# Masked queries split between two engines, and the second scores of an attention layer on four row strips

**Profiler page.** How to read it: one execution, slowest core, us unless ns; L and a number is a source line. 1 busy time by engine, 2 the same in 40 slices (tenths; PEclk the granted TensorE clock), 3 DMA queues, 4 the chain that set the end, 5 groups by cost and what they waited for, 6 DMA issues and landing times.

```text
span 550.8 us, 13823 instructions
## 1 busy us (share of the span) xinstructions
PE 455.9 (83%) x4739; PEld 361.7 (66%) x4740; DVE 354.1 (64%) x958; ACT 185.7 (34%) x392; POOL 188.3 (34%) x158
## 2 busy tenths in 40 slices
PE   4977999999999999999998977300599999999990
PEld 2845767677677766777766654300588898888880
DVE  6676686888887888888886644383245544554450
ACT  3332244262352532624425152231122333233320
POOL 5541000013040120220401202084366776676742
PEclk9998899999999999999997756555699999999995
DMA  7961000100000001000011300100133334333431
GB/s 187 374 250 72 1 1 2 36 3 15 19 0 14 19 0 33 0 15 19 0 36 52 137 19 3 33 1 10 39 60 58 61 65 67 57 61 65 67 48 15
DMA packets 20126, 27.73 MB, mean 50 GB/s; under 512 B 5594, under 2 KB 16314, under 8 KB 19970
## 3 DMA queue, kind: packets, MB, share of 16 engines
q0 software_dynamic: 8560, 9.12, 10.2%
q1 hardware_dynamic: 11106, 15.89, 8.8%
q10 hardware_dynamic: 432, 2.36, 1.1%
HBM read 19.46 MB, written 7.90 MB: 50 GB/s over the span
## 4 chain that ended last, share of the span: by engine, by line
PE 65%; DVE 14%; ACT 5%; issue 5%; DMA 4%; POOL 3%; ACTq 0%; SPq 0%; POOLq 0%; DVEq 0%
PE bank L1196 10%; PE bank L866 6%; PE bank L853 6%; PE bank L1041 5%; PE bank L959 4%; PE bank L941 4%; PE bank L926 3%; PE bank L1019 3%; PE bank L1212 3%; DVE top L1481 3%; POOL lists L742 3%; PE bank L895 3%; PE bank L1205 2%; ACT soft L572 2%; DMA out<-soft 2%
## 5 line engine op out<-in xcount | busy, mean ns | idle before, releaser
L724 POOL TENSOR_TENSOR ln_rstd<-ln_var,half 128x2 f32<-128x2 f32 x16 | 11.3, 709 | 199.3 <-DVE ln_var L1397 191.0
L765 POOL DMA_INDIRECT out<-soft x39 | 61.6, 1579 | 37.0 <-SPq L496 17.0
L1481 DVE TENSOR_REDUCE top<-bank 128x2 f32<-128x512 f32 x96 | 61.0, 684 | 14.8 <-PE bank L926 14.7
L742 POOL DMA_INDIRECT lists<-entry,place_u x32 | 45.6, 1426 | 61.3 <-DVE place_u L1471 54.0
L1634 DVE TENSOR_TENSOR tile_lo<-bank,tile_hi 128x256 fp32r<-128x256 f32 x40 | 17.0, 425 | 74.1 <-ACT tile_hi L661 74.1
L572 ACT ACTIVATE soft<-bank 128x512 f32<-128x512 f32 x96 | 49.6, 602 | 26.7 <-PE bank L947 26.6
L671 ACT ACTIVATE soft<-bank 128x384 f32<-128x384 f32 x39 | 19.2, 492 | 96.7 <-PE bank L1205 96.7
L758 POOL DMA_INDIRECT soft<-rows,soft x40 | 39.4, 984 | 26.6 <-issue 11.0
L1212 PE MATMUL bank<-w_d,soft 128*128 x234 | 44.6, 327 | 0.7 <-ACT soft L671 0.7
L1196 PE MATMUL bank<-arena,tile_hi 128*128 x156 | 40.8, 343 | 0.0
L1212 PEld LDWEIGHTS bank<-w_d,soft 128*128 128x128 f32 x234 | 39.3, 189 | 1.2 <-issue 1.2
(11 more groups left out here) (190 smaller groups left out, 984.8 us busy)
## 6 DMA issues: line engine op xcount, KB each, us to landing
w_gu<-in_w_gu SPq DMA_DIRECT2D x5, 768.0 KB
w_d<-in_w_d SPq DMA_DIRECT2D x8, 288.0 KB
w_gu<-in_w_gu ACTq DMA_DIRECT2D x3, 768.0 KB
xt<-in_xt SPq DMA_DIRECT2D x1, 1536.0 KB, 13.8
out<-xt SPq DMA_DIRECT2D x8, 192.0 KB
rows<-normed SPq DMA_DIRECT2D x8, 192.0 KB, 2.0
w_gu<-in_xc SPq DMA_DIRECT2D x1, 1344.0 KB, 11.0
w_d<-in_w SPq DMA_DIRECT2D x1, 960.0 KB, 14.9
```

Source lines behind the costliest of these rows:

```text
L742: nc.gpsimd.indirect_dma_start(list_dram, bass.IndirectOffsetOnAxis(ap=place_u[:, t, k:k + 1], axis=0), entry[:, t, k, :], None).then_inc( ...
L765: nc.gpsimd.indirect_dma_start(out, bass.IndirectOffsetOnAxis(ap=row_u[:, j:j + 1], axis=0), y[:, j % 2, :], None, compute_op=ALU.add).the ...
L1481: nc.vector.tensor_reduce(top[1][:, :, j], ps[r][:].rearrange("p (t m) -> p t m", t=BT), AX.X, ALU.max).then_inc(freed[r], 1)
```

**Old kernel.**

| What | us |
|---|---|
| median of 3 runs | 551.24 (550.81 to 551.95) |
| the profiled execution | 552.63 |
| its span in the profile | 550.8 |
| TensorE, VectorE, ScalarE, GpSimd busy | 455.9, 354.1, 185.7, 188.3 |
| one multiply of VectorE for half of the masked queries (L1489, mean of 16) | 1.73 |
| the matmuls of layer 1's weighted sum (L1041) in a steady pass, on the chain | 2.78 |

**Computes.**

```python
# layer 0: attention in 8x8 windows, 12 heads of 16, inputs group-normalised
attn = jnp.einsum('bhwnld,bhwnmd->bhwnlm', q, k) / SCALE + bias
p = jax.nn.softmax(attn, axis=-1)
o = jnp.einsum('bhwnlm,bhwnmd->bhwnld', p, v)
...
# layer 1: attention over the 256 tokens of an image, 12 heads of 16
dots = jnp.einsum('bhnd,bhmd->bhnm', q, k) * SCALE
attn = jax.nn.softmax(dots, axis=-1)
out = jnp.einsum('bhnm,bhmd->bhnd', attn, v)
...
# layer 2: 8 experts, the two best of each token
x = x + _L0_conv_ref(_gn(x), ...)
t = t + _L1_attn_ref(_ln_t(t), ...)
t = t + _L1_ffn_ref(_ln_t(t), ...)
```

**Change tried.** VectorE now makes half 0 of `q_blk` alone. Half 1 is made by ScalarE, straight from PSUM, in six activations of 96x256 with the head's mask as scale, placed after its copy of the normed tokens at the end of the pass (in the first pass, after its copy of the layer 1 weights) and ahead of the group norm of the next image. Each half has a semaphore. `scores_t_1` issues the matmuls of four heads, one on each strip, in turn, after taking all four banks; before it did so for two heads at a time.

```diff
-        s_qblk = [sem("s_qblk0")]
+        s_qblk = [sem(f"s_qblk0{c}") for c in range(KC)]
...
+                def queries_0():
+                    act.wait_ge(filled["q"], ps_.use("q", "q", HEAD) + 1)
+                    act.wait_ge(s_qblk[0], ps_.batch[HEAD] + 1)
+                    for h in range(HC):
+                        st = nc.scalar.activation(q_blk[0][0:CP, 1, h, :], ps["q"][0:CP, HW:2 * HW], ACT.Copy,
+                                                  scale=head_mask[:, h:h + 1])
+                    st.then_inc(s_qblk[1], 1)
+                    act.wait_ge(s_qblk[1], ps_.batch[HEAD] + 1)
+                    act.sem_inc(freed["q"], 1)
...
                     nc.scalar.activation(in_hi[:], ps["m"][:].rearrange("p (k t) -> p k t", k=2), ACT.Copy).then_inc(s_in_hi, 1)
+                if HEAD in on:
+                    queries_0()
                 if HEAD in on and not ps_.opening:
                     group_normed((ps_.batch[HEAD] + 1) % B)
...
                 def scores_t_1(first, last):
-                    for j0 in range(first, last, 2):
-                        both = (j0, j0 + 1)
-                        for j in both:
-                            r = RING_BANK[("st", j, 1)]
-                            take(r, ("st", j), 1)
-                        for t in range(BT):
-                            for k, part in enumerate((k_hi, k_lo)):
-                                for j in both:
...
+                    four = range(first, last)
+                    for j in four:
+                        take(RING_BANK[("st", j, 1)], ("st", j), 1)
+                    for t in range(BT):
+                        for k, part in enumerate((k_hi, k_lo)):
+                            for j in four:
+                                g, rows = strip(j)
+                                nc.tensor.matmul(ps[RING_BANK[("st", j, 1)]][:, t * HW:(t + 1) * HW],
+                                                 part[rows, g, t * P:(t + 1) * P], q_part[rows, g, :],
+                                                 start=(k == 0), stop=False, skip_group_check=True)
+                        for j in four:
...
-                        pe.wait_ge(s_qblk[0], KC * batch[0] + c + 1)
+                        pe.wait_ge(s_qblk[c], batch[0] + 1)
...
-                def queries_0(c):
-                    if c == 0:
-                        wait_filled("q", "q", HEAD)
-                    q = ps["q"][0:CP, c * HW:(c + 1) * HW]
-                    nc.vector.tensor_tensor(q_blk[0][0:CP, c], ...
+                def queries_0():
+                    wait_filled("q", "q", HEAD)
+                    q = ps["q"][0:CP, 0:HW]
+                    nc.vector.tensor_tensor(q_blk[0][0:CP, 0], ...
```

More of the change, by code:

```diff
@@ new lines, in scores_t_1 @@
+                    four = range(first, last)
+                    assert last - first == STRIPS
+                    for j in four:
[8 more added lines that the diff above has]
+                        for j in four:
+                            g, rows = strip(j)
+                            r = RING_BANK[("st", j, 1)]
+                            mm = nc.tensor.matmul(ps[r][:, t * HW:(t + 1) * HW],
+                                                  ident_b[rows, rows.start + g:rows.start + g + 1].to_broadcast([32, P]),
+                                                  shift[1][rows, :], start=False, stop=True, skip_group_check=True)
+                            if t == BT - 1:
+                                mm.then_inc(filled[r], 1)
@@ L1482, in maxima_1 @@
                                                 AX.X, ALU.max).then_inc(freed[r], 1)
-                def queries_0(c):
-                    if c == 0:
-                        wait_filled("q", "q", HEAD)
-                    q = ps["q"][0:CP, c * HW:(c + 1) * HW]
-                    nc.vector.tensor_tensor(q_blk[0][0:CP, c], q[:, None, :].to_broadcast([CP, HC, HW]),
+                def queries_0():
+                    wait_filled("q", "q", HEAD)
+                    q = ps["q"][0:CP, 0:HW]
+                    nc.vector.tensor_tensor(q_blk[0][0:CP, 0], q[:, None, :].to_broadcast([CP, HC, HW]),
                                             head_mask[:, :, None].to_broadcast([CP, HC, HW]), ALU.mult).then_inc(s_qblk[0], 1)
-                    if c == KC - 1:
-                        dve.wait_ge(s_qblk[0], KC * batch[HEAD] + KC)
-                        dve.sem_inc(freed["q"], 1)
                 if 0 in on:
@@ L1557, in run @@
                 if HEAD in on and not ps_.first:
-                    queries_0(0)
-                    queries_0(1)
+                    queries_0()
                 if 0 in on:
```

**Effect.** Slower: a run takes 1.4% more time than it did.

The changed kernel takes 559.47 us (median of 4 runs, 558.11 to 560.54) against 551.60 us (4 runs, 550.81 to 553.65): ratio 1.0136, 95% interval 1.0098 to 1.0173, so 5.4 to 9.5 us slower. The profiled execution took 558.11 us with a span of 556.3 us, 5.5 us over the span before; it is the fastest of the four, so the traces show somewhat less than the medians do.

A forecast was written before the change was run, and what follows sets the result against it. TensorE and ScalarE were taken to bound the steady pass in turn, between the attention's shifts and weighted sum. Early losses of +4.4 to +6.9 and −3 for the strips gave +1.4 to +3.9 us, about 553.8 us, range 550.9 to 556.5.

The forecast's parts named there:

- Where the loss would arise, and the stalls' length: First two passes: ScalarE's six activations, 1.7 to 3.0 us, delay the third score bank; 3.2 to 4.4 and 1.2 to 2.5 us lost.
- What these stalls cost: Opening and next pass: the waits for ScalarE's activations were counted at their full length, +4.4 to +6.9 us together.
- +4.4 to +6.9: Sum in us of the losses in the opening, 3.2 to 4.4, and in the next pass, 1.2 to 2.5.
- −3 for the strips: Second scores on four strips: 0.36 us saved in each of eight passes, rather more at half clock, 3 us in all.
- The strips' gain of 0.36 us a pass: Second scores: a group of four heads drops one matmul period; the first group's saving waits, only the second's 0.36 us survives.
- off that path, so its saving buys nothing: Steady passes: TensorE and ScalarE bound the pass in turn, so relieving VectorE of one 1.73 us multiply gains nothing.
- The other side: Opening's delay partly absorbed, both groups' savings survive, 0.72 us a pass: 549.5 us; faster by over 0.2% had chance 0.13.

**Why the prediction was wrong.**

**The main cause.** The change is 1.36% (7.5 us) slower because ScalarE, in its fixed order, reaches the second half of the masked queries too late in the first two passes that it makes them: TensorE waits 3.4 us until 31.05 us, behind a 1.80 us weight copy, and 1.8 us until 60.58 us. With VectorE making these two groups again, and all else of the change kept, the kernel took 551.35 us, 0.24% under the kernel before. Restoring only the first left +0.36%, only the second +0.68%.

**Where the loss would arise, and the stalls' length: right.** Forecast was that six activations cost 1.7 to 3.0 us, that steady passes cover them and the first two don't, with 3.2 to 4.4 and 1.2 to 2.5 us lost. They take 2.27 us. The third score bank moved, against the first of its pass, from 1.15 us to 4.64 us behind it in the opening, 3.5 us more, and then from 54.32 to 60.58 us while the delay ahead of it was 4.4 us, 1.9 us more: 5.4 us in all.

**What these stalls cost: the step that failed.** The sum, "+4.4 to +6.9" for the stalls and −3 for the strips, had both terms wrong in size, and both errors made the kernel slower than forecast. The first took a stall's length for its price. With the two stalls removed one by one they were worth 5.1 and 3.3 us, 8.4 us for 5.4 us of stall. These two prices have intervals of about 2 us each, so the later one may well be its 1.9 us; the opening's excess is the clearer one, and it comes with the granted clock. In the changed kernel's trace the clock is 0.51 from 32 to 39 us and 0.57 from 45 to 53 us, where it was 1.00 and 0.82; the delay grows by 1.2 us between the third score bank and the output projection of that pass and by 0.7 us more before the next pass, with no new wait: 3.5 us of stall and 1.9 us of slower work are 5.4 us, beside the 5.1 us measured. From the first transposed maxima to the first score bank of the next pass it is 24.4 us in the traces of all three kernels that have this stall unfilled, and 22.5 us in three of the four that don't have it. The fourth of these, the kernel before with the four-strip order alone, had 24.1 us and a clock of 0.76 and 0.57 in the two stretches, with no stall at all; so a late opening is not the only thing that brings the low clock about. Over the runs the four kernels whose third score bank comes late in the opening spent 115 to 119 us at 1.2 GHz (4 to 11 runs each), the others 103 to 107 us (9 to 20 runs each).

By which path the late opening lowers the clock is open: with 23 matmuls of no use put into the two stalls the kernel still spent 115 us at 1.2 GHz and took 559.62 us, so TensorE's standing idle in these two waits is not shown to be the cause. The Trainium skill ("TensorE: Matmul & The Clock Gate", What's actually happening) says that the gate grants either half or all of 2.4 GHz by how busy the engine has been of late; the traces agree on the two levels, and filling the two waits was not enough to keep the upper one.

A third stretch at 1.2 GHz, 0.57 from 66 to 74 us in the changed kernel's trace, does not come from the stalls. The same work ran at 1.00 in the kernel that kept both stalls but not the four-strip order, and at 0.57 in the kernel with both stalls removed; in the kernel before it had 0.79. The 1.45 us of delay that the two traces show there is tied to neither half of the change by any trace, and is best read as a difference between executions.

**The strips' gain of 0.36 us a pass: right in size in the steady passes, wrong in its reason and in its sum.** (The attention with the strips is over 256 tokens; the prediction's 512 was a slip that no number rests on.) The forecast was that a group of four heads drops one of three matmul periods, that the first group's saving is lost to waiting for four banks, and that the second's survives. In the trace the group's last period is gone, 0.93 us from 226.09 to the next work where it was 1.28 us; the second group waits 0.27 us for an exponential; the pass is 0.38 us shorter. There is a third group, which the forecast left out: its saving is lost as well, as the transposes behind it wait 1.04 us for ScalarE where they waited 0.67 us. But the forecast also called VectorE "off that path, so its saving buys nothing". That step fell: with only the four-strip order put into the kernel before, the pass stayed at 36.18 us and the kernel at 1.0005 of before; with only the queries moved it was 36.14 us; only with both was it 35.8 us. Two chains, TensorE's scores and VectorE's router, ended within 0.3 us of each other at the rank matmul, the first of the router's counting matmuls, and shortening one exposed the other. With the strips alone the transposes ahead of it came 0.35 us earlier, and TensorE then stood 0.28 us longer for VectorE's result.

**The gain in all: 3 us forecast, about 1.3 us measured.** The kernel without the two stalls was 0.24% under the kernel before (0.03% to 0.46%). In the traces five steady passes gain 0.38 us each, 1.9 us together. In the last passes no gain stands clear of the granted clock, and the third pass loses. Taking four banks at once costs time where little stands between the groups, and in the third pass, the first with the 256-token attention, the router isn't there yet to fill the gap. From the maxima of that attention to the next pass's it was 21.15 us in the kernel before and 21.13 us with the queries alone moved, and 21.5 us in all six kernels with the four-strip order: 0.36 us lost, at full clock. TensorE's timeline in the kernel before, between these maxima:

```profile
73.84 0.29 PE L904 MATMUL bank<-ident_b,top_b 128*128 128x128 bf16 x2 [0.26 <-DVE top_b L1545]
```

and with the four-strip order alone, where two waits stand between them:

```profile
76.06 0.29 PE L904 MATMUL bank<-ident_b,top_b 128*128 128x128 bf16 x2 [0.26 <-DVE top_b L1544]
...
81.27 0.51 PE L940 MATMUL bank<-arena 32*128 32x256 f32 x8 [0.69 <-ACT soft L572]
...
84.47 0.51 PE L940 MATMUL bank<-arena 32*128 32x256 f32 x8 [0.30 <-ACT soft L572]
...
97.57 0.28 PE L904 MATMUL bank<-ident_b,top_b 128*128 128x128 bf16 x2
```

**The other side** was that the opening's delay is partly absorbed, because VectorE and TensorE wait elsewhere for ScalarE and GpSimd, and that two groups' savings survive, 0.72 us a pass. Neither held: with the opening's stall alone left the kernel was 1.0068 of before, and the steady pass gained 0.38 us.

**What to carry to other kernels.**

Place moved work by the pass in which its engine is last free, not by the steady one: an item appended to an engine's list is cheap where the loop leaves it idle and dear in the prologue, where the same list holds one-off copies. Keep the old placement for the prologue passes (here it turned +1.36% into −0.24%). Before calling an engine slack, look how far ahead of its reader its last result lands: the router's result landed 0.22 us before its reader, and 0.15 us of that remained even when the reader was waiting for it, which was less than the 0.36 us that was to be gained elsewhere. And before tying a slow stretch of one trace to a change, look for the same stretch in a kernel that has the change's effect and in one that hasn't: a stretch at 1.2 GHz here stood in both kinds.

**What the runs showed of the hardware.**

The 32-row matmuls of four strips into four banks went through as fast as those of two: eight in 0.51 us where four took 0.50 us. The Trainium skill ("TensorEngine Tiling (Array Packing)", Key Properties) says that tiles operate independently of one another; the traces agree, from two strips to four.

Six queued 96x256 activations from PSUM with a per-partition scale took 2.27 us, 0.38 us each. The Trainium skill ("ScalarE: Activation LUTs", What ACT_TABLE_LOAD costs) gives 186 ns plus 0.833 ns an element, 93 ns more for a pointer operand and 93 ns of overlap; the estimate by it is 0.40 us each, 2.5 us for six, and the trace is a little under.

The granted clock varied from run to run even where the kernel is the same: 0.899 to 0.908 as mean over 20 runs of the kernel before, with times from 549.90 to 554.52 us. A difference of half a per cent needs many runs here, while the length of one pass in a stretch at full clock, from the seventh pass's maxima to the eighth's, repeats between traces to 0.04 us: 36.14 to 36.18 us in the three kernels without one of the two halves of the change, 35.78 to 35.80 us in the five with both.
